# Order of products and fillers in two attentions and in the last feed-forward of a two-layer kernel, silu as one function, residual sums of the last tiles moved

## The chip, the cores and the metric

The kernel runs on one core of one Trainium2 chip. A core has TensorE (PE, matrix products into PSUM), VectorE (DVE), ScalarE (ACT), GpSimd (POOL) and SyncE (SP), which here issues the transfers. Each engine runs its own list of instructions in order; they wait for each other by semaphores. PSUM has eight banks of 512 fp32 columns, and a bank can be written again only when its reader is through. The metric is the device time of one execution in microseconds (us), median of several runs; less is better. The profile shows one execution and, slice by slice, the clock granted to TensorE as a share of full speed: 1.0 is 2.4 GHz, 0.5 is 1.2 GHz.

## What is computed

Two layers over x (4 batches of 256 tokens of 128 numbers), each an attention to a context and a feed-forward part, each with layer norm ahead and a residual sum behind:

```python
x = x + mha16x8(layernorm(x), ctx, Wq, Wk, Wv, Wo)          # 16 heads of 8
x = x + ffn0(layernorm(x))    # weights merged per batch from 8 task matrices by a gate; gelu
x = x + attn16x64(layernorm(x), ctx + 128 memory keys and values)   # 16 heads of 64
x = x + ffn1(layernorm(x))    # router, top 2 of 8

# ffn1, with cw the routing weights of a token
hid = silu(x @ Wg) * (x @ Wu)                       # 4 experts of 64
routed = sum_e cw[e] * (hid[e] @ Wd[e]) + (cw[4] + cw[6]) * x + cw[7] * relu(x)
out = routed + causal_conv4(x)
```

All of it is fp32 but for the products that only find row maxima for the softmax, which run in bf16.

## The kernel before

The 1024 tokens are 8 tiles of 128 (two to a batch). All that TensorE does is a list of units made by `schedule()`: a unit is a kind, a key, the PSUM banks it writes and the engines that read it (`"a"` ScalarE, `"v"` VectorE). The same list sets the order of TensorE, ScalarE and VectorE; each engine walks through it and takes the units that concern it. `small` gives a unit the next bank of a ring, `two` and `double` two banks, `step` none; `place` puts a list of them. So a unit that is added, left out or moved also changes the banks of those behind it, and thereby whom they wait for.

The kinds that the change touches:

- First attention, per batch `b` and set `g` of four heads: `a0` (bf16 scores, of which VectorE takes row maxima, lines 1499), `t0` (transposes the maxima of a batch; VectorE adds them to the queries, line 1508), `s0` (scores, exponentials on ScalarE), `o0` (context products), `d0` (sums of the exponentials; VectorE divides, line 1520), `w0` (output product). `qd` and `xt0` make queries of later batches. The loop in lines 196 to 212 places maxima two or three units ahead of the scores, then the entries of the table `dense`, then `o0`. `s0` of a batch needs `t0`'s sum of that batch.
- `v1` and `k1` are values and keys of the second attention, independent of x; they are spread over the first attention and what follows.
- `warm` are fillers: two products of 512 columns (four passes in the trace, `psum<-gwide`) whose result nobody reads.
- First feed-forward: `gc`, `mb` (gate), `m1`, `m2` (merging of the weights, four units each of 16 passes), `u1` (first layer, two units a batch, gelu on ScalarE), `y1` (second layer), `xt2` (transposes after the norm), `q1` (queries of the second attention).
- Second attention: `a1` (bf16 maxima, line 1574; two units per pair of heads), `parts1` and `t1` (maxima split in two bf16 parts, transposed, copied), `s1`, `o1`, `w1`. The list `beside` holds what stands between the maxima of batch 0. From there 32 score groups `s1` follow, with the maxima of the next batch between them, and the last feed-forward of earlier batches from the tables `finishing` and `ends`.
- Last feed-forward, per tile `t`: `gu` (gate and up products; ScalarE takes tanh(x/2) of the gate half, line 1219), `swish` (VectorE: (tanh + 1) times gate, line 1624, then times up, line 1627), `weigh` (times the routing weights, line 1636; their inverse carries the factor 1/2), `ht` (transposes, copied by ScalarE, line 1226), `f3` (output product and, in the last batch, two identity products that add the residual parts `through`), `cv` (convolution of the last batch), `xt3`, `rt`, `route`, `gates` (router), `pass`.
- `table` makes ScalarE load the function table of gelu or of exp ahead of its first use.

Of the kernel before, what the change touches and what calls it, by code (L numbers as in the profile page):

```python
# [91 lines left out]
def schedule():  # L92
# [135 lines left out]
    warm(2)  # L228
# [6 lines left out]
    small("v1", (3, 0), "a", wide)  # L235
# [5 lines left out]
    warm(2)  # L241
# [6 lines left out]
    for k in range(4):  # L248
        small("m2", (k,), "v", wide)
# [4 lines left out]
    small("v1", (3, 1), "a", wide)  # L254
# [72 lines left out]
    at_slot(31, ("relu", (2,), "A"), ("ht", (4,), "a"))  # L327
# [42 lines left out]
    place([("xt3", (B - 1,), "a"), ("f3", (t,), "v"), ("rt", (B - 1,), "a"), ("route", (B - 1, 0), ""),  # L370
           ("route", (B - 1, 1), ""), ("f3", (t + 1,), "v")], everything)
# [1352 lines left out]
```

## Time and profile before

| | us |
|---|---|
| median of 3 runs | 357.48 |
| lowest and highest | 357.05, 358.5 |
| the profiled execution, whole | 358.58 |
| its span, first to last instruction | 356.5 |
| TensorE busy in the span | 330.9 (93%) |
| VectorE busy | 213.3 (60%) |
| ScalarE busy | 172.0 (48%) |
| GpSimd busy | 131.9 (37%) |

The stages in the span: first attention to about 106, first feed-forward to about 143, maxima of the second attention to about 167, its score groups to about 332, the end from there. The weights have all come in before 40, and TensorE waits for no transfer after that. A timeline row is a run of like instructions: start, us from its first start to its last end, engine, line, what it writes and reads, shape, how many, and in brackets how long the engine was idle ahead of it and who ended that ("issue" where the profile shows no one). Matmuls are pipelined: the next group starts a little before the end of the one ahead. An fp32 product is two passes, and the count is that of passes.

### The profile page before, as it was taken

How to read it: one execution, taken by the hardware profiler on the slowest of the kernel's cores; microseconds unless marked ns; L12 is line 12 of the kernel's file. 1: busy time of each engine (PE TensorE's matmuls, PEld its weight loads, DVE VectorE, ACT ScalarE, POOL GpSimd, SP SyncE). 2: the span in 40 equal slices, each digit the busy share in tenths (PEclk: the TensorE clock that was granted, in tenths of full speed). 3: DMA queues.
4: the chain of work that ended last, by engine and by line, in shares of the span. 5: the costliest groups of instructions: out<-in, count | busy, mean ns of one | idle time of the engine just before them, and what ended most of it. 6: DMA issues, size and time to landing. Idle time of an engine off the chain costs nothing.

```text
span 356.5 us, 7361 instructions
## 1 busy us (share of the span) xinstructions
PE 330.9 (93%) x2792; PEld 214.7 (60%) x2792; DVE 213.3 (60%) x401; ACT 172.0 (48%) x296; POOL 131.9 (37%) x162
## 2 busy tenths in 40 slices
PE   8989888899999999897999999999998989998966
PEld 4555444455566897454566666766654767665644
DVE  1979578784233342779544474564597566548864
ACT  3246456667864014425555556445754327364113
POOL 7711302020202002224555567545462665686020
PEclk9999899999999999999999999999999999999999
DMA  5896200002010000001000102001010021002000
GB/s 163 346 425 231 65 17 1 2 2 61 17 43 3 0 2 1 3 14 45 2 2 4 59 4 61 3 1 62 24 40 2 4 59 32 1 3 82 10 7 22
DMA packets 14114, 17.13 MB, mean 48 GB/s; under 512 B 3841, under 2 KB 12417, under 8 KB 13441
## 3 DMA queue, kind: packets, MB, share of 16 engines
q1 hardware_dynamic: 14080, 16.67, 13.7%
q8 instruction: 23, 0.38, 0.4%
q14 instruction: 11, 0.08, 0.1%
HBM read 15.50 MB, written 1.11 MB: 47 GB/s over the span
## 4 chain that ended last, share of the span: by engine, by line
PE 77%; DVE 18%; issue 3%; POOL 1%; ACT 0%; DVEq 0%; POOLq 0%
PE psum L656 74%; DVE nm L1499 4%; DVE neg_max L1574 4%; DVE rden L1520 1%; PE psum L680 1%; DVE rden L1601 1%; DVE stats L1389 1%; DVE xn L1401 1%; DVE cw_sum L1435 1%; POOL rstd L1253 1%; DVE late_sb L1624 1%; PE psum L963 1%; DVE r_q L1432 1%; PE psum L737 1%; DVE late_sb L1627 0%
## 5 line engine op out<-in xcount | busy, mean ns | idle before, releaser
L1574 DVE TENSOR_REDUCE neg_max<-psum 128x2 f32<-128x768 f32 x64 | 60.1, 956 | 43.0 <-PE psum L656 42.9
L1159 ACT ACTIVATE r_p<-psum 128x1536 f32<-128x1536 f32 x32 | 46.4, 1451 | 44.4 <-PE psum L656 44.3
L656 PE MATMUL psum<-r_q,r_ko 64*128 64x256 f32 x384 | 53.6, 376 | 0.0
L656 PE MATMUL psum<-r_p,r_v 128*32 128x256 f32 (+1 forms) x512 | 52.0, 397 | 0.0
L1252 POOL TENSOR_SCALAR veps<-mv 128x2 f32<-128x2 f32 x16 | 3.7, 229 | 130.1 <-DVE mv L1392 130.1
L1499 DVE TENSOR_REDUCE nm<-psum 128x2 f32<-128x512 f32 x64 | 39.6, 685 | 8.2 <-PE psum L656 8.1
L656 PEld LDWEIGHTS psum<-r_q,r_ko 64*128 64x128 f32 x384 | 42.4, 187 | 2.5
L1354 POOL TENSOR_TENSOR late_sb<-r_p 128x512 f32<-128x512 f32 x21 | 27.3, 1299 | 42.6 <-ACT r_p L1159 34.4
L1093 ACT ACTIVATE r_p<-psum 128x1024 f32<-128x1024 f32 x32 | 31.0, 1021 | 17.1 <-PE psum L656 17.1
L656 PEld LDWEIGHTS psum<-r_p,r_v 128*32 128x32 f32 (+1 forms) x512 | 23.0, 125 | 23.4 <-issue 12.0
L656 PE MATMUL psum<-nmt,r_w 64*128 64x512 bf16 (+1 forms) x128 | 32.8, 323 | 0.0
L656 PE MATMUL psum<-r_ko 32*128 32x256 f32 (+1 forms) x384 | 27.2, 352 | 3.7 <-issue 3.2
L1355 POOL TENSOR_TENSOR late_sb<-late_sb,r_p 128x512 f32<-128x512 f32 x21 | 27.2, 1295 | 1.6
L656 PEld LDWEIGHTS psum<-r_ko 32*128 32x128 f32 (+1 forms) x384 | 17.9, 153 | 14.7 <-issue 11.3
L656 PE MATMUL psum<-r_ko,r_q 64*128 64x384 bf16 x128 | 21.3, 335 | 5.9 <-DVE neg_max L1574 5.2
L1354 POOL TENSOR_TENSOR nm<-r_p 128x512 f32<-128x512 f32 x10 | 12.8, 1280 | 20.1 <-ACT r_p L1159 15.4
L656 PE MATMUL psum<-xt,r_w 128*64 128x256 f32 x128 | 19.7, 394 | 0.0
L656 PE MATMUL psum<-gwide 128*128 128x512 f32 x32 | 18.1, 693 | 1.3 <-POOL gwide L1239 1.3
L656 PE MATMUL psum<-r_p 128*64 128x256 f32 x128 | 19.2, 379 | 0.0
L656 PE MATMUL psum<-ctx_sb,r_w 128*64 128x256 f32 (+1 forms) x96 | 18.9, 385 | 0.1
L656 PEld LDWEIGHTS psum<-r_ko,r_q 64*128 64x128 bf16 x128 | 6.6, 93 | 20.5 <-issue 10.3
L1293 POOL TENSOR_TENSOR x_sb<-x_sb,rows_sb 128x128 f32<-128x128 f32 x32 | 14.1, 465 | 13.0 <-DVE xn L1401 9.9
(164 smaller groups left out, 552.9 us busy)
## 6 DMA issues: line engine op xcount, KB each, us to landing
r_q<-in_tw SPq DMA_DIRECT2D x4, 1024.0 KB, 15.8
r_q<-inverse_rows SPq DMA_DIRECT2D x24, 128.0 KB, 3.0
late_sb<-in_late SPq DMA_DIRECT2D x1, 1484.0 KB, 10.5
r_ko<-in_mem_k SPq DMA_DIRECT2D x4, 256.0 KB, 4.0
rows_sb<-in_rows SPq DMA_DIRECT2D x1, 836.0 KB, 7.0
r_w<-in_wv SPq DMA_DIRECT2D x1, 512.0 KB, 11.3
r_w<-in_wk SPq DMA_DIRECT2D x1, 512.0 KB, 15.2
r_w<-in_wq SPq DMA_DIRECT2D x1, 512.0 KB, 19.7
```

Source lines behind the costliest of these rows:

```text
L656: return nc.tensor.matmul(o, w, m, start=start, stop=stop, skip_group_check=True)
L680: mm = nc.tensor.transpose(bank(o, slice(t * P, (t + 1) * P)), xn[:, b * TB + t, :], ident)
L737: mm = nc.tensor.transpose(bank(o, slice(qt * P, (qt + 1) * P)), nm0[:, nm_buffer(b, part), qt, :], ident)
L963: mm = nc.tensor.transpose(bank(o, slice(c * P, (c + 1) * P)), hid[t % 2][:, c * P:(c + 1) * P], ident)
L1093: nc.scalar.activation(p0[:, n % 4].rearrange("p j k s -> p j (k s)"), psum[:, o:o + 2, :], ACT.Exp, scale=float(DK0) ** -0.5).then_inc(se ...
L1159: nc.scalar.activation(p1[:, n % 2], scores1, ACT.Exp, scale=float(DK1) ** -0.5).then_inc(sem("s1_read_a"), 1)
L1252: then(nc.gpsimd.tensor_scalar(veps[:, t], mv[:, t, 1], EPS, None, ALU.add))
L1293: ins = nc.gpsimd.tensor_tensor(xb[layer][:, t, :], xs[layer][:, t, :], row(key), ALU.add)
L1354: then(nc.gpsimd.tensor_tensor(to, tokens[:, :, 0, :], tokens[:, :, 1, :], ALU.add))
L1355: nc.gpsimd.tensor_tensor(to, to, p1[:, pair % 2, 2 * TB:, :], ALU.add).then_inc(sem("key_sum_ready"), 1)
L1499: signal(nc.vector.tensor_reduce(nm0[:, nm_buffer(b, 1 if b == 0 and u >= 4 else 0), :, row_:row_ + 1], bank(index["a0", (b, u)][1][j]).re ...
L1574: signal(nc.vector.tensor_reduce(neg_max1[:, b % 2, qt, :, c], psum[:, o:o + 2, 0:keys], AX.X, ALU.max, negate=True), kind)
```

## The change

Six things change, all but two by the order of the units:

1. Sets (0,3), (1,3), (2,3) of the first attention: `t0` of the next batch moves behind one `o0` group (and in (0,3) with `qd` behind both).
2. Sets (1,1), (2,1), (3,1): the first entry of `dense`, a `v1` or `k1` product, goes ahead of the last maxima unit.
3. The fillers ahead of `xt1(3)` become `v1(3,0)` and `v1(3,1)`; the place of the former behind `gc` is taken by `k1(1,4)` and `k1(1,5)`. The fillers ahead of `u1(0)` go, and `m2(0)` moves there. `u1(3)` moves from the maxima of the second attention to directly behind `u1(2)`.
4. `ht(4)` moves from the slot of the last score group to behind `o1` of the group ahead of it. The fillers of the end move from behind `ht(5)` to behind `w1(3)`, ahead of `swish(5)`.
5. For the tiles 5, 6 and 7 ScalarE takes silu of the gate half as one function, with its table loaded ahead of `gu(5)`, and VectorE multiplies once (times 2, times up) instead of twice.
6. The identity products of the last two tiles leave `f3` and become a unit of their own, `rest`: `rest(6)`, `ht(6)`, `rest(7)`, `f3(6)`, `ht(7)`, `f3(7)` instead of `ht(6)`, `ht(7)`, `f3(6)`, `f3(7)` with the identity products inside.

```diff
-        (0, 3): [("xt0", (3,), "a"), ("t0", (1, 2), "v"), ("qd", (3,), "a")],
+        (0, 3): [("xt0", (3,), "a")],
...
+    last_maxima = {(1, 3): [("t0", (2, 2), "v")], (2, 3): [("t0", (3, 2), "v")]}
+    behind = {(0, 3): [("t0", (1, 2), "v"), ("qd", (3,), "a")]}
...
         scores(b, g)
+        ready = 1 if b and g == 1 else 0
+        place(dense[b, g][:ready], narrow0)
         for key in due[-1:]:
             two("a0", key, "v", narrow0)
-        place(dense[b, g], narrow0)
+        place(dense[b, g][ready:], narrow0)
         if g:
             small("o0", (b, g - 1), "a", narrow0)
+        place(last_maxima.get((b, g), ()), narrow0)
         if g == SETS - 1:
             small("o0", (b, g), "a", narrow0)
+        place(behind.get((b, g), ()), narrow0)
...
-    warm(2)
+    for j in range(2):
+        small("v1", (3, j), "a", wide)
     small("xt1", (B - 1,), "a", wide)
...
-    small("v1", (3, 0), "a", wide)
+    for c in range(4, 6):
+        small("k1", (1, c), "a", wide)
     small("mb", (), "v", wide)
...
-    warm(2)
+    small("m2", (0,), "v", wide)
...
     u1(0)
-    for k in range(4):
+    for k in range(1, 4):
         small("m2", (k,), "v", wide)
     u1(1)
     small("y1", (0,), "v", wide)
     u1(2)
     step("norm", (2, 0))
-    small("v1", (3, 1), "a", wide)
+    u1(3)
...
     beside = [
-        [("u1", (3, 0), "a")],
-        [("u1", (3, 1), "a"), ("xt2", (1,), "a")],
+        [],
+        [("xt2", (1,), "a")],
...
+    step("table", (2,), "a")
     small("gu", (t + 1,), "av", (2, 3, 4, 5))
     small("w1", (B - 1,), "v", narrow1[::3])
+    warm(2)
     place([("swish", (t + 1,), ""), ("weigh", (t + 1,), ""), ("norm", (3, B - 1), ""), part("pass", B - 2),
-           ("ht", (t + 1,), "a")], everything)
-    warm(2)
...
-    place([("ht", (t,), "a"), ("swish", (t + 1,), ""), ("weigh", (t + 1,), ""), ("ht", (t + 1,), "a")],
-          everything)
-    for i in range(TB):
-        step("f3", (t + i,))
+    step("rest", (t,), "-")
+    place([("ht", (t,), "a"), ("swish", (t + 1,), ""), ("weigh", (t + 1,), "")], everything)
+    step("rest", (t + 1,), "-")
+    step("f3", (t,))
+    small("ht", (t + 1,), "a", everything)
+    step("f3", (t + 1,))
...
+                    if t < late_tiles:
+                        ins = nc.scalar.activation(gu_t[t % 2], bank(o, slice(0, 256)), ACT.Tanh, scale=0.5)
+                    else:
+                        ins = nc.scalar.activation(gu_t[t % 2], bank(o, slice(0, 256)), ACT.Silu)
+                    ins.then_inc(sem("gu_read_a"), 1)
...
+                    if t >= late_tiles:
+                        signal(nc.vector.scalar_tensor_tensor(w, gt, 2.0, bank(o, slice(256, 512)), ALU.mult,
+                                                              ALU.mult), "gu")
+                        continue
```

TensorE at the end of set (0,3) of the first attention, before. `xn` is transposed by `xt0(3)`, `nm` by `t0`; `xt,early_sb` is `qd(3)`, `r_p,r_v` are the two `o0` groups, `r_ko` the maxima and scores of the next batch:

```order
L680 MATMUL psum<-early_sb,xn 128x128 [waits xn_ready,early_loaded,a0_read_v]
L680 MATMUL psum<-early_sb,xn 128x128
L737 MATMUL psum<-early_sb,nm 128x128 [waits a0_read_v]
L737 MATMUL psum<-early_sb,nm 128x128
L656 MATMUL psum<-xt,early_sb 128x256 [waits xt0_read_a,a0_read_v]
L656 MATMUL psum<-r_p,r_v 32x256 [waits s0_read_a,a0_read_v]
L656 MATMUL psum<-r_p,r_v 32x256 x7
L656 MATMUL psum<-r_p,r_v 32x256 [waits s0_read_a,xt0_read_a]
L656 MATMUL psum<-r_p,r_v 32x256 x7
L656 MATMUL psum<-r_ko 128x256 [waits q0_spread_2,k0_spread_2,qd_read_a,t0_read_v]
L656 MATMUL psum<-r_ko 128x256 x3
L656 MATMUL psum<-r_ko 128x256 [waits t0_read_v,s0_read_a]
```

The same place after the change:

```order
L691 MATMUL psum<-early_sb,xn 128x128 [waits xn_ready,early_loaded,a0_read_v]
L691 MATMUL psum<-early_sb,xn 128x128
L667 MATMUL psum<-r_p,r_v 32x256 [waits s0_read_a,a0_read_v]
L667 MATMUL psum<-r_p,r_v 32x256 x7
L667 MATMUL psum<-r_p,r_v 32x256 [waits s0_read_a,a0_read_v]
L667 MATMUL psum<-r_p,r_v 32x256 x7
L748 MATMUL psum<-early_sb,nm 128x128 [waits a0_read_v]
L748 MATMUL psum<-early_sb,nm 128x128
L667 MATMUL psum<-xt,early_sb 128x256 [waits xt0_read_a]
L667 MATMUL psum<-r_ko 128x256 [waits q0_spread_2,k0_spread_2,o0_read_a]
L667 MATMUL psum<-r_ko 128x256 x3
L667 MATMUL psum<-r_ko 128x256 [waits t0_read_v,s0_read_a]
```

Both `o0` groups stand ahead of `t0` and `qd` now, and the transposes are the last but one thing ahead of the next batch.

TensorE where the second attention begins, before: `ident_bf,nm_part` is `t1(0)`, the three `r_ko,r_q` are the first maxima units of batch 1, `nmt,r_w` opens the first score group:

```order
L865 MATMUL psum<-ident_bf,nm_part 128x128 [waits ident_ready,nm_part1_ready]
L865 MATMUL psum<-ident_bf,nm_part 128x128
L656 MATMUL psum<-r_ko,r_q 128x384 [waits k1_read_a,q1_read_a,mem_k_loaded]
L656 MATMUL psum<-r_ko,r_q 128x384
L656 MATMUL psum<-r_ko,r_q 128x384 [waits k1_read_a,q1_read_a,mem_k_loaded,t1_read_v,o0_read_a]
L656 MATMUL psum<-r_ko,r_q 128x384
L656 MATMUL psum<-r_ko,r_q 128x384 [waits k1_read_a,q1_read_a,mem_k_loaded,a1_read_v]
L656 MATMUL psum<-r_ko,r_q 128x384
L656 MATMUL psum<-nmt,r_w 128x256 [waits t1_read_v,a1_read_v,pick_max_ready,q1_read_a]
```

After:

```order
L876 MATMUL psum<-ident_bf,nm_part 128x128 [waits ident_ready,nm_part1_ready,k1_read_a]
L876 MATMUL psum<-ident_bf,nm_part 128x128
L667 MATMUL psum<-r_ko,r_q 128x384 [waits k1_read_a,q1_read_a,mem_k_loaded,t1_read_v,o0_read_a]
L667 MATMUL psum<-r_ko,r_q 128x384
L667 MATMUL psum<-r_ko,r_q 128x384 [waits k1_read_a,q1_read_a,mem_k_loaded,a1_read_v]
L667 MATMUL psum<-r_ko,r_q 128x384
L667 MATMUL psum<-r_ko,r_q 128x384 [waits k1_read_a,q1_read_a,mem_k_loaded,a1_read_v]
L667 MATMUL psum<-r_ko,r_q 128x384
L667 MATMUL psum<-nmt,r_w 128x256 [waits t1_read_v,q1_read_a,pick_max_ready,a1_read_v]
```

The order of the units is the same, but the ring has moved on: the first unit now has the banks (6, 7) that the second had, and with them its wait for `t1_read_v`; the second and third share banks 0 and 1.

TensorE behind `w1(3)` (`r_w,r_ko`), before: `L963` is `ht(5)`, `gwide` the fillers, `L680` is `xt3(3)`:

```order
L656 MATMUL psum<-r_w,r_ko 128x128
L963 MATMUL psum<-early_sb,r_w 128x128 [waits hid_ready,gu_read_v,gu_read_a]
L963 MATMUL psum<-early_sb,r_w 128x128
L656 MATMUL psum<-gwide 128x512 [waits w1_read_v]
L656 MATMUL psum<-gwide 128x512
L680 MATMUL psum<-early_sb,xn 128x128 [waits xn_ready,o1_read_v]
```

After:

```order
L667 MATMUL psum<-r_w,r_ko 128x128
L667 MATMUL psum<-gwide 128x512 [waits gwide_ready,gu_read_v,gu_read_a]
L667 MATMUL psum<-gwide 128x512
L974 MATMUL psum<-early_sb,r_w 128x128 [waits hid_ready,o1_read_v]
L974 MATMUL psum<-early_sb,r_w 128x128
L691 MATMUL psum<-early_sb,xn 128x128 [waits xn_ready,ht_read_a]
```

The fillers stand first and take a bank last used by `gu(5)`, so they wait for its readers (`gu_read_v`, `gu_read_a`).

## Rows read from the trace of the kernel before

**Rows 1.** The chain that ended last, shares of the span by engine (page).
```profile
PE 77%; DVE 18%; issue 3%; POOL 1%; ACT 0%; DVEq 0%; POOLq 0%
```

**Rows 2.** Timeline of TensorE, end of set (0,3): `t0`, two `o0` groups, next batch.
```profile
41.23 0.60 PE L737 MATMUL psum<-early_sb,nm 128*128 128x128 f32 x2 [1.45 <-DVE nm L1499]
...
42.62 2.95 PE L656 MATMUL psum<-r_p,r_v 128*32 128x256 f32 x32
45.50 1.61 PE L656 MATMUL psum<-r_ko 32*128 32x256 bf16 x24
```

**Rows 3.** Window 41.30:44.70: length, busy time by engine, granted clock, DMA share, GB/s.
```profile
41.30:44.70 3.40, 3.40 (x24) 1.66 (x28) 1.22 (x1) 0.55 (x2) 0.00 (x0) 0.50 0.11 39
```

**Rows 4.** Timeline of VectorE at the same place: maxima, then the sum.
```profile
37.40 3.68 DVE L1499 TENSOR_REDUCE nm<-psum 128x2 f32<-128x512 f32 x6 [1.56 <-PE psum L656]
41.87 1.22 DVE L1508 TENSOR_TENSOR r_ko<-r_ko,psum 128x1024 f32<-128x1024 f32 x1 [0.79 <-PE psum L737]
```

**Rows 5.** Timeline of TensorE, sets (1,1), (1,3) and (2,3).
```profile
51.56 0.40 PE L656 MATMUL psum<-r_ko 32*128 32x256 bf16 x4 [1.07 <-issue]
...
53.07 0.61 PE L656 MATMUL psum<-late_sb,r_ko 128*128 128x128 f32 x4
...
61.30 0.41 PE L737 MATMUL psum<-early_sb,nm 128*128 128x128 f32 x2 [1.11 <-DVE nm L1499]
61.64 1.93 PE L656 MATMUL psum<-r_p,r_v 128*32 128x256 f32 x32
...
80.60 0.41 PE L737 MATMUL psum<-early_sb,nm 128*128 128x128 f32 x2 [0.20 <-DVE nm L1499]
```

**Rows 6.** Timeline of VectorE, set (1,1): maxima behind the division.
```profile
51.37 2.48 DVE L1499 TENSOR_REDUCE nm<-psum 128x2 f32<-128x512 f32 x4
```

**Rows 7.** Timeline of TensorE: fillers, `u1(0)`, the four `m2` steps.
```profile
121.33 1.94 PE L656 MATMUL psum<-gwide 128*128 128x512 f32 x4
123.10 1.89 PE L656 MATMUL psum<-xt,r_p 128*128 128x256 f32 x8
124.83 7.25 PE L656 MATMUL psum<-gdiag,r_q 128*128 128x64 f32 x64
```

**Rows 8.** Timeline of TensorE: first half of `u1(3)`.
```profile
143.80 1.13 PE L656 MATMUL psum<-xt,r_p 128*128 128x256 f32 x4
```

**Rows 9.** Timeline of VectorE: residual sum of `y1(2)`; first maxima of batch 1.
```profile
152.39 0.42 DVE L1565 TENSOR_TENSOR x_sb<-psum,x_sb 128x256 f32<-128x256 f32 x1 [1.16 <-PE psum L656]
...
166.74 2.69 DVE L1574 TENSOR_REDUCE neg_max<-psum 128x2 f32<-128x768 f32 x3
```

**Rows 10.** Timeline of TensorE: third maxima unit of batch 1.
```profile
167.80 0.35 PE L656 MATMUL psum<-r_ko,r_q 64*128 64x384 bf16 x2 [0.60 <-DVE neg_max L1574]
```

**Rows 11.** Timeline of TensorE, the end: `ht(5)`, `xt3`, `ht(6)`, last output sum.
```profile
342.53 0.41 PE L963 MATMUL psum<-early_sb,r_w 128*128 128x128 f32 x2 [2.76 <-DVE r_w L1636]
...
344.50 0.38 PE L680 MATMUL psum<-early_sb,xn 128*128 128x128 f32 x2
...
350.60 0.41 PE L963 MATMUL psum<-early_sb,r_w 128*128 128x128 f32 x2 [0.30 <-DVE r_w L1636]
...
353.56 0.61 PE L656 MATMUL psum<-late_sb,r_w 128*128 128x128 f32 x4
```

**Rows 12.** Timeline of VectorE: product behind a division, `swish(5)`, second half of `swish(6)`.
```profile
331.86 0.42 DVE L1602 TENSOR_TENSOR r_ko<-psum,rden 128x256 f32<-128x256 f32 x1
...
340.96 0.39 DVE L1624 SCALAR_TENSOR_TENSOR late_sb<-r_w,psum 128x256 f32<-128x256 f32 x1
...
349.45 0.42 DVE L1627 TENSOR_TENSOR late_sb<-late_sb,psum 128x256 f32<-128x256 f32 x1
```

**Rows 13.** Timeline of ScalarE: tanh of `gu(5)`.
```profile
336.24 0.38 ACT L1219 ACTIVATE r_w<-psum 128x256 f32<-128x256 f32 x1 [5.17 <-PE psum L656]
```

**Rows 14.** Groups of ScalarE: loads of tables (busy us, mean ns; idle before).
```profile
L1147 ACT ACT_TABLE_LOAD x2 | 2.6, 1283 | 0.0
```

**Rows 15.** Window over the maxima of the second attention, columns as in rows 3.
```profile
143.30:167.80 24.50, 20.60 (x136) 11.90 (x137) 19.62 (x37) 10.19 (x23) 7.67 (x13) 1.00 0.08 22
```

More of the change, by code:

```diff
@@ L260, in schedule @@
     beside = [
-        [("u1", (3, 0), "a")],
-        [("u1", (3, 1), "a"), ("xt2", (1,), "a")],
+        [],
+        [("xt2", (1,), "a")],
         [("y1", (2,), "v")],
-        [("norm", (2, 2), ""), ("k1", (1, 4), "a")],
+        [("norm", (2, 2), "")],
         [("xt2", (2,), "a"), ("y1", (3,), "v")],
-        [("norm", (2, 3), ""), ("k1", (1, 5), "a"), ("k1", (1, 6), "a")],
+        [("norm", (2, 3), ""), ("k1", (1, 6), "a")],
         [("xt2", (3,), "a"), ("k1", (1, 7), "a")],
@@ L326, in schedule @@
     at_slot(30, ("route", (2, 1), ""), part("gates", 2), *gate_up(4), ("weigh", (4,), ""), ("f3", (3,), "v"))
-    at_slot(31, ("relu", (2,), "A"), ("ht", (4,), "a"))
+    at_slot(31, ("relu", (2,), "A"))
     def nothing_ahead(n):
@@ L364, in schedule @@
     t = NT - 2 * TB
+    step("table", (2,), "a")
     small("gu", (t + 1,), "av", (2, 3, 4, 5))
     small("w1", (B - 1,), "v", narrow1[::3])
+    warm(2)
     place([("swish", (t + 1,), ""), ("weigh", (t + 1,), ""), ("norm", (3, B - 1), ""), part("pass", B - 2),
-           ("ht", (t + 1,), "a")], everything)
-    warm(2)
-    place([("xt3", (B - 1,), "a"), ("f3", (t,), "v"), ("rt", (B - 1,), "a"), ("route", (B - 1, 0), ""),
-           ("route", (B - 1, 1), ""), ("f3", (t + 1,), "v")], everything)
+           ("ht", (t + 1,), "a"), ("xt3", (B - 1,), "a"), ("f3", (t,), "v"), ("rt", (B - 1,), "a"),
+           ("route", (B - 1, 0), ""), ("route", (B - 1, 1), ""), ("f3", (t + 1,), "v")], everything)
     t = NT - TB
@@ L504, in xattn_ffn_kernel @@
         mb1 = sb("mb1", [P, FC, B])
-        table_row = sb("table_row", [P, 2])
+        table_row = sb("table_row", [P, 3])
         key_sum = [late_sb[:, PACK["w1"][1] + i * 2 * S:PACK["w1"][1] + (i + 1) * 2 * S].rearrange(
@@ L555, in bank @@
             return psum[parts_, n, cols]
+        late_tiles = NT - TB - 1
         groups = [(b, half) for b in range(B) for half in range(2) if group_duos(b, half)]
@@ L973, in cv, with rest @@
                 return mm
+            def rest(o, t):
+                pe.wait_ge(sem("through_ready"), t - NT + TB + 1)
+                for i in (t, t - NT + TB):
+                    matmul(bank(o, slice(0, D)), ident, xs[2][:, i, :], start=False, stop=False)
             def f3(o, t):
@@ L978, in f3 @@
                     matmul(bank(o, slice(0, D)), conv[:, t * P:(t + 1) * P], ident, stop=False)
-                else:
-                    pe.wait_ge(sem("through_ready"), t - NT + TB + 1)
-                    for i in (t, t - NT + TB):
-                        matmul(bank(o, slice(0, D)), ident, xs[2][:, i, :], start=False, stop=False)
                 pe.wait_ge(sem("ht_read_a"), t + 1)
@@ L1010, in _ @@
                 if not banks:
+                    if kind == "rest":
+                        rest(index["cv", key][1][0], *key)
                     if kind == "f3":
@@ L1218, in _ @@
                         act.wait_ge(sem("gu_read_v"), t - 1)
-                    nc.scalar.activation(gu_t[t % 2], bank(o, slice(0, 256)), ACT.Tanh,
-                                         scale=0.5).then_inc(sem("gu_read_a"), 1)
+                    if t < late_tiles:
[3 more added lines that the diff above has]
+                    ins.then_inc(sem("gu_read_a"), 1)
                 elif kind == "ht":
@@ L1622, in _ @@
                     dve.wait_ge(sem("gu_read_a"), t + 1)
-                    then(nc.vector.scalar_tensor_tensor(w, gt, 1.0, bank(o, slice(0, 256)), ALU.add, ALU.mult))
                     if t >= 2:
                         dve.wait_ge(sem("hid_ready"), t - 1)
+                    if t >= late_tiles:
+                        signal(nc.vector.scalar_tensor_tensor(w, gt, 2.0, bank(o, slice(256, 512)), ALU.mult,
+                                                              ALU.mult), "gu")
+                        continue
+                    then(nc.vector.scalar_tensor_tensor(w, gt, 1.0, bank(o, slice(0, 256)), ALU.add, ALU.mult))
                     signal(nc.vector.tensor_tensor(w, w, bank(o, slice(256, 512)), ALU.mult), "gu")
```

4 lines of the change are left out of this document (2 added, 2 removed), and 4 rows, old and new, of the table dense.

## The prediction

> **What bounds the kernel now.** I read the chain of work that ended last first: 77% of it is TensorE, 18% VectorE, and no transfer [rows 1]. So time is gained where TensorE has nothing to issue, or issues what nobody needs, and given back where VectorE becomes the later one. Then I read TensorE's timeline for idle time, and beside it those of VectorE and ScalarE for what had ended by then. Times below are the profile's clock; a step "gives" what the next step of the chain starts earlier.
>
> **Part 1, first attention.** At the end of set (0,3) TensorE waits 1.45 us for the last score maxima before it can transpose them (`t0`), and only then issues `qd` and two groups of context products (`o0`), which need no maxima [rows 2]. These two groups take 2.88 us from start to the next start (42.62 to 45.50); a pair later takes 1.93 [rows 2, 5]. The reason stands in the windows: the granted clock is 0.50 from 41.30 to 44.70, the lower of the two levels (1.2 GHz), right after that wait [rows 3]. The order now is `o0`, `o0`, `t0`, `qd`. The maxima run from 37.40 to 41.08, six of 0.61 [rows 4]. The bank of the first `o0` is read at 39.85, so it issues at 40.0 and ends at 41.0; the second runs to 42.0 at full clock; `t0` is done at 42.45 instead of 41.8. VectorE's sum takes 1.22 [rows 4] and ends at 43.67, and the scores of the next batch, which wait for it, start at 43.8 instead of 45.50 + 0.26 = 45.76. That gives **2.0**. What is late next is this sum: `t0` is later than it could be by the groups put ahead of it. Were the clock still halved there, the groups would take 1.44 each and the gain were 1.0; above 2.7 nothing can go, since the maxima end at 41.08 and transposes, sum and their hand-overs follow (41.08 + 0.14 + 0.45 + 1.22 + 0.13 = 43.0).
>
> In sets (1,1) and (2,1) a value product (`v1`) goes ahead of the last maxima product, which had waited 1.07 at 51.56 for VectorE's division [rows 5]. But the banks move too: the maxima product now takes a bank that VectorE reads first at 51.37 + 0.61 = 51.98 [rows 6]. It issues at 52.12, and `w0` behind it waits for the second read, 52.59 + 0.14 = 52.73, where it began at 53.07 [rows 5]. So a wait of 1.07 gives only 0.34.
>
> In set (1,3) one `o0` goes ahead of `t0`, which waited 1.11 [rows 5]. The maxima ended 0.14 ahead of it, at 61.16, and now 0.34 earlier, at 60.8; `t0` ends at 61.35, the sum of 1.22 at 62.57, and the scores start at 62.7 instead of 63.77 (two groups of 0.94 behind 61.64, and 0.26): 1.07 with the 0.34 in it. In set (2,3) `t0` waited only 0.20 [rows 5]. There `o0` in front delays it from 80.60 - 0.34 to 80.87, the sum ends at 82.5, and the scores start at 82.65 instead of 82.81 (80.94 and two groups): 0.16 of the 0.34 is left. Together part 1 gives 1.96 + 1.07 + 0.16 = **3.2** (1.8 if the clock still falls or `o0` waits for ScalarE's exponentials, at most 3.8 if the banks of (1,1) don't bite). After 83 nothing changes until 107, and TensorE is the chain there.
>
> **Part 2, between the attentions.** The first pair of fillers becomes two `v1` products, four passes of the same size: 0. The product behind `gc` becomes two `k1` products: 0 within 0.1. The pair ahead of `u1(0)` goes; it stood from 121.33 to 123.10 [rows 7]. One of the four `m2` steps (7.25 us, 1.8 each [rows 7]) moves into its place, which also covers VectorE's last read of `m1`. So `u1(1)` and `y1(0)` come **1.77** earlier: all other matmuls stay, these 4 go.
>
> Then the two `u1(3)` steps and two `k1` leave the stretch of maxima (143 to 166). The first half of `u1(3)` stood at 143.80 with 1.13 [rows 8], the second behind the next product's maxima; each took TensorE about 1 us. They now fill TensorE behind `u1(2)`, where it had issued a `v1` and waited. With them gone `y1(2)` starts when VectorE has read the fourth maximum; VectorE, which waited 1.16 for `y1(2)` at 152.39 [rows 9], is at this step 3.0 earlier, 1.25 more than the 1.77. From there the stretch is VectorE's, without idle but for the wait for `y1(3)`, so the rest of the removed TensorE work gives nothing.
>
> Against it stands a bank exchange at its end. Before, the first maxima product of batch 1 has banks 0 and 1 and needs nothing, so VectorE goes from its copy straight to three reads from 166.74 [rows 9]; the third product, at 167.80, waited for the first of them, and the first score group follows it [rows 10]. Now the first product takes 6 and 7 and waits for the copy, the second takes 0 and 1, and the third waits for the read of the second. Counted from the copy's end, VectorE starts its read 0.47 later, and the score group waits for two reads instead of one, 0.87 more: -1.36. Part 2: 1.77 + 1.25 - 1.36 = **1.66** (0.4 if leaving the stretch brings nothing, 3.0 if the exchange costs nothing). The score groups of the second attention keep their order and the units whose banks they reuse, so their 144 us shift as a block.
>
> **Part 3, the end.** `ht(4)` waited for VectorE; moved behind `o1`, it leaves that wait open, but the last `o1` needs a division whose product ends at 331.86 + 0.42 = 332.28 [rows 12], where TensorE stands today: 0. The new table load is the size of the two others, 1.28 [rows 14], and lies in ScalarE's idle 5.17 ahead of 336.24 [rows 13]: 0; its next functions come from the same table, no other load follows in the order. If silu took longer than the 0.38 of tanh there, VectorE's routing, which ends behind it, would cover that.
>
> The pair of fillers moves ahead of `ht(5)`. TensorE is idle 2.76 to 342.53 [rows 11], so the fillers seem free there. But their bank is now that of `gu(5)`: they wait for the one silu product that VectorE has at 340.96 + 0.39 [rows 12]. They issue at 341.5, take 1.77 as in [rows 7], `ht(5)` 0.25, and `xt3` starts at 343.5 instead of 344.50: **1.0**, where a free bank would give 1.5.
>
> Behind it each of two tiles loses a VectorE product of 0.42 plus 0.04 [rows 12], so behind the 1.0 the second weighting ends 1.9 earlier. TensorE, free at 350.30 before (350.60 less 0.30 [rows 11]), is so at 349.2 to 349.3, issues the residual sums of 0.45 and `ht(6)` at once, the first output sum at 350.6, `ht(7)` at 351.04, and after ScalarE's copy the last sum at 351.98 instead of 353.56 [rows 11]: 1.58 in all. Part 3: **1.58** (1.0 to 2.1: whether the two copies are waited for).
>
> **Sum.** 3.2 + 1.66 + 1.58 = 6.44 us. The profiled execution took 358.58, its span 356.5 and 2.08 around it; the change makes its span 350.1 and its time 352.1. It lies 1.1 above the median of the three runs, 357.48, to which I apply the same difference: 351.0.
>
> **Rivals.** (a) A phase of half clock as in [rows 3] stays at set (0,3) or comes elsewhere. It cost 3.4 us at half speed, about 1.6: 352.6. For it: TensorE is emptier in the stretch of maxima and waits before the fillers. Against it: the wait of 2.76 at 342.53 did not lower the clock [rows 11]. Chance 0.17.
>
> (b) The stretch of maxima doesn't shorten, the exchange of banks still costs: part 2 gives 0.4, 352.3. For it: VectorE already is the chain in half of it. Chance 0.10.
>
> (c) Products put into waits wait themselves: part 1 gives nothing, part 2 0.4: 355.5 to 356, no difference one can measure. For it: 1.07 turned into 0.34 above. Chance 0.04.
>
> (d) Slower. In the stretch 143.3 to 167.8 TensorE is busy 20.6 of 24.5 us [rows 15]; 3 of them leave, with the waits for VectorE left. If the clock fell there and stayed at 1.2 GHz, the other 17.6 would be 35.2 in 21.4 us: +13.8, 364.8. It decides from about 12 us at half clock, when 8.2 are lost. Against it: before, each such wait is under a microsecond and the clock stays full. Chance 0.03.
>
> The Trainium skill, page "TensorE: Matmul & The Clock Gate", Part 1, says that the gate sets the clock by how busy TensorE has been recently. By that rule taking fillers away and leaving waits is what makes (d), with 364.8 where the sum has 351.0; the trace bears it out only in part, since of two waits the shorter (1.45) was followed by half clock and the longer (2.76) was not.
>
> (e) More: neither banks of (1,1) nor the exchange cost anything: 349.4. Chance 0.06.
>
> The forecast itself has 0.60. The range 349.3 to 353.5 holds it, (a), (b) and most of (e), and the bounds of the parts, which won't all fall on one side. A measurement of this kernel can tell 0.5%, 1.8 us. Faster by more: 0.60 + 0.17 + 0.10 + 0.06 = 0.93; within: 0.04; slower: 0.03.
>
> **What would show it.** Part 1: no wait of over 0.3 ahead of `o0` at 40, granted clock 1.00 from 41 to 45, a wait of 0.6 to 0.8 ahead of the scores at about 43.8. Part 2: no `gwide` matmul between 20 and 330; the maxima stretch some 22 us instead of 24.5, with VectorE idle about once; two reads ahead of the first score group. Part 3: fillers that wait for VectorE's product and start 1.7 after `w1`; the span's last sum 8.5 after `xt3` instead of 9.1. Wrong would be a granted clock of 0.50 anywhere behind 10 us, or a second attention (score groups of batches 0 to 3) longer than before.

## The result, and the profile after

| | before | after |
|---|---|---|
| median of 20 executions each | 358.26 | 354.43 |
| lowest and highest | 356.57, 361.48 | 353.56, 359.38 |
| the profiled execution, whole | 358.58 | 353.56 |
| its span | 356.5 | 351.8 |

The ratio is 0.9913, 95% interval 0.9894 to 0.9932: the kernel is faster by 3.1 us (2.4 to 3.8); the two medians are 3.8 apart. The forecast was 351.0 with a range that ended at 353.5, so the sign was right and the gain about half of what was forecast.

The chain of the kernel after, by engine (page), has less VectorE than [rows 1] and now some transfers (DMA, and SPq, which is SyncE issuing them):

```profile
PE 77%; DVE 14%; issue 3%; DMA 2%; ACT 1%; SPq 1%; POOL 1%; DVEq 0%; POOLq 0%
```

**First attention.** TensorE's timeline at the places of [rows 2] and [rows 5] (start, duration, what; in brackets the idle time ahead):

```profile
38.78 0.44 PE L691 MATMUL psum<-early_sb,xn 128*128 128x128 f32 x2
39.37 2.10 PE L667 MATMUL psum<-r_p,r_v 128*32 128x256 f32 x32 [0.16 <-DVE nm L1516]
41.40 0.44 PE L748 MATMUL psum<-early_sb,nm 128*128 128x128 f32 x2
...
42.99 1.74 PE L667 MATMUL psum<-r_ko 32*128 32x256 bf16 x24 [0.72 <-DMA r_ko<-dense_rows]
...
50.32 0.71 PE L667 MATMUL psum<-late_sb,r_ko 128*128 128x128 f32 x4
...
58.66 0.41 PE L748 MATMUL psum<-early_sb,nm 128*128 128x128 f32 x2
59.00 1.07 PE L667 MATMUL psum<-r_p,r_v 128*32 128x256 f32 x16
60.01 2.04 PE L667 MATMUL psum<-r_ko 32*128 32x256 bf16 x24
...
79.84 1.27 PE L667 MATMUL psum<-r_ko 32*128 32x256 f32 x16 [0.40 <-DVE r_ko L1525]
```

The two `o0` groups start at 39.37 and take 2.10 together, where they took 2.88 behind the wait. The granted clock is 1.00 there. New in the row at 42.99 is a wait of 0.72 for a transfer. The queries of batch 2 are written to memory and read back, as the chain of waits shows (start, duration, what):

```profile
36.69 2.59 DMA dense_rows<-r_w
...
40.29 2.45 DMA r_ko<-dense_rows
```

They are back at 42.74; in the kernel before nothing waited for them. It costs nothing here, since the scores behind it wait for the sum of the maxima, which ends at 43.10: `xt0(3)` to the `v1` product behind the scores is 5.88, as in the kernel `p1` below, which doesn't wait for the transfer.

**Between the attentions.** The fillers are gone. But the window of the maxima stretch has what no window but [rows 3] had before, a granted clock at the lower level, 0.52 as the mean of the window (columns as in [rows 3], the clock third from the end):

```profile
142.72:146.10 3.38, 3.38 (x17) 1.67 (x16) 2.47 (x4) 0.86 (x2) 0.00 (x0) 0.52 0.02 5
```

TensorE's timeline tells what came ahead of it, and further on the exchange of banks that [rows 10] answers to:

```profile
122.11 5.47 PE L667 MATMUL psum<-gdiag,r_q 128*128 128x64 f32 x48
...
141.53 0.35 PE L667 MATMUL psum<-r_ko,r_q 64*128 64x384 bf16 x2 [1.55 <-DVE neg_max L1591]
...
145.15 1.54 PE L667 MATMUL psum<-r_p,r_q 128*128 128x128 f32 x8
...
164.80 0.35 PE L667 MATMUL psum<-r_ko,r_q 64*128 64x384 bf16 x2 [1.73 <-DVE neg_max L1591]
```

and VectorE's, for [rows 9]:

```profile
144.94 1.82 DVE L1591 TENSOR_REDUCE neg_max<-psum 128x2 f32<-128x768 f32 x2 [0.91 <-PE psum L667]
148.06 0.42 DVE L1582 TENSOR_TENSOR x_sb<-psum,x_sb 128x256 f32<-128x256 f32 x1 [1.30 <-PE psum L667]
...
162.88 1.82 DVE L1591 TENSOR_REDUCE neg_max<-psum 128x2 f32<-128x768 f32 x2 [0.48 <-PE psum L667]
```

A granted clock of 0.50 behind 10 us was the prediction's own sign of being wrong. Where `u1(3)` had stood TensorE waits 1.55. Then the first eight passes of `y1(2)` take 1.54 instead of the 1.06 of the next eight. VectorE still waits 1.30 for `y1(2)` (148.06), where it waited 1.16 before.

**The end**, TensorE's timeline for [rows 11]:

```profile
338.35 1.96 PE L667 MATMUL psum<-gwide 128*128 128x512 f32 x4 [1.67 <-issue]
340.15 0.38 PE L974 MATMUL psum<-early_sb,r_w 128*128 128x128 f32 x2
340.36 0.38 PE L691 MATMUL psum<-early_sb,xn 128*128 128x128 f32 x2
...
348.76 0.71 PE L667 MATMUL psum<-late_sb,r_w 128*128 128x128 f32 x4 [0.47 <-ACT r_w L1243]
```

The wait of 1.67 has no releaser in this row; in the kernel `x_fill1` below the same wait is 1.72 and ended by VectorE's `late_sb`, the silu product.

Where the 4.80 between the two last output sums (353.56, 348.76) come from:

| place | forecast | trace of after against before |
|---|---|---|
| up to `xt0(3)` (39.35, 38.78) | 0 | 0.57 |
| set (0,3) | 2.0 | 1.94 |
| sets (1,1) to (2,3) | 1.2 | 0.35 |
| fillers ahead of `u1(0)` | 1.77 | 1.74 |
| `u1(3)` and `k1` out of the maxima | 1.25 | 0 |
| exchange of banks | -1.36 | -1.39 |
| the end | 1.58 | 1.71 |
| rest (small steps between) | 0 | -0.12 |

The 0.57 isn't the change's: in the profiles of all kernels below `xt0(3)` starts anywhere from 38.19 to 39.51. The first theory was then: three terms stand, the emptied stretch gave nothing because the clock fell there, part 1 was sized too high.

**How the executions spread.** Executions of one kernel differ by how long TensorE ran at half clock, and their mean granted clock tells it. At 0.995 of a span of 356 some 3.6 us were at 0.50, one phase like [rows 3]; at 0.998 and above there was none to speak of. Of the kernel before, run beside the experiments on three chips, 13 of 54 executions had none (median 356.34), 30 had one (358.20) and 11 more (360.35). Of the kernel after, 10 of 20 had one (0.994 or 0.995, median 354.15), 9 more (356.58) and one none; that one took 354.43, no less than those with one phase, and the runs don't show why. So the profiled execution of before, with its one phase, is typical, but the phase is no fixed part of the kernel. The profiled execution of after is the fastest of its 20 and lies 0.87 below their median.

### The profile page after: what moved, and what is told of

It reads as the page before. It is cut to its first block, busy times and chain, and to the rows that moved or that the text cites. A ratio compares the mean times of both kernels' runs of the same rounds, so it can differ in the third digit from the quotient of the medians.

```text
span 351.8 us, 7340 instructions
## 1 busy us (share of the span) xinstructions
PE 327.6 (93%) x2784; PEld 213.1 (61%) x2784; DVE 212.0 (60%) x398; ACT 173.4 (49%) x298; POOL 132.2 (38%) x162
## 4 chain that ended last, share of the span: by engine, by line
PE 77%; DVE 14%; issue 3%; DMA 2%; ACT 1%; SPq 1%; POOL 1%; DVEq 0%; POOLq 0%
PE psum L667 75%; DVE neg_max L1591 4%; DMA dense_rows<-r_w 2%; DVE rden L1537 2%; PE psum L691 1%; DVE nm L1516 1%; SPq L617 1%; DVE rden L1618 1%; DMA r_ko<-dense_rows 1%; DVE xn L1418 1%; DVE cw_sum L1452 1%; DVE stats L1406 1%; ACT r_p L1107 1%; DVE r_q L1449 1%; PE psum L974 1%
## 5 line engine op out<-in xcount | busy, mean ns | idle before, releaser
L667 PE MATMUL psum<-gwide 128*128 128x512 f32 x24 | 14.0, 715 | 3.0 <-issue 1.7
```

Of the source, the lines that this page charges most:

```text
L667: return nc.tensor.matmul(o, w, m, start=start, stop=stop, skip_group_check=True)
```

## The experiments

Twelve kernels, in three groups of four (`p1` to `x_ring`, `b_fill` to `x_u1`, `p13` to `x_end`), each group on its own chip beside the kernel before. The theory to begin with (A in the expectations): the parts' gains stand as in the table above and add up, and only the emptied stretch lost its term to the clock. The rivals: the forecast's own sums (B), and phases that appear elsewhere in executions that the two profiles don't show (C).

**Each part alone.** `p1`, `p2`, `p3` are the kernel before with the edits of part 1 (points 1 and 2 of the change), part 2 (point 3) and part 3 (points 4 to 6).

> Part 1 alone (first attention), on the kernel before. Theory A, read from the changed kernel's trace: the scores after set (0,3) start 1.9 earlier, sets (1,1) and (2,1) give 0.24 and nothing, (1,3) about 0.4, so 2.3 us in all, 356.0 where the kernel before has 358.3, with no stretch of granted clock 0.50 left in the trace. Rival B (the forecast): 3.2 us, 355.1. Rival C (half clock elsewhere in many executions): under 1.5 us, over 356.8, with a stretch at 0.50 somewhere else.

Measured: ratio 1.0013 (0.9984 to 1.0041), median 357.8: no gain at all. Rival C came closest. Of the 12 executions 2 had the clock at 1.00 throughout (356.56) and 7 one phase (357.65). The profiled one had none, so it doesn't show where the phase went. At full clock part 1 is worth 0.66 in the traces (below), which the two executions do not show either: those of the kernel before without a phase have 356.34.

> Part 2 alone (between the attentions), on the kernel before. Theory A: the fillers give 1.75, the bank exchange takes 1.4, and the emptied stretch of maxima gives nothing because the granted clock falls to 0.50 there for about 3 us after a wait of 1.5; in sum 0.3 to 0.4, no difference to measure (358.0). In some executions the low clock lasts longer, and the kernel is up to 1 us slower than before. Rival B (the forecast): 1.66 us, 356.6. The stretch at 0.50 of set (0,3) stays in either case.

Measured: ratio 1.0068 (1.0030 to 1.0106), median 359.99: slower by 2.4 us, worse than either theory. The phase that was expected to stay at set (0,3) is not in its trace. In all 9 executions the clock was 0.990 or below. The profiled one has three phases, in the emptied stretch (twice as long as the others), behind the exchange of banks and at the end (windows of `p2`, columns as in [rows 3]):

```profile
142.80:149.80 7.00, 6.55 (x29) 4.54 (x30) 3.90 (x5) 0.86 (x2) 0.00 (x0) 0.51 0.01 2
166.80:170.30 3.50, 3.20 (x18) 2.94 (x20) 1.16 (x2) 0.00 (x0) 0.00 (x0) 0.51 0.02 5
344.20:347.80 3.60, 3.60 (x11) 2.20 (x10) 0.73 (x2) 0.38 (x1) 0.48 (x2) 0.53 0.00 0
```

At set (0,3) its timeline of TensorE has the wait of [rows 2], and this time no phase behind it:

```profile
40.85 0.41 PE L739 MATMUL psum<-early_sb,nm 128*128 128x128 f32 x2 [1.45 <-DVE nm L1501]
```

> Part 3 alone (the end, silu), on the kernel before. Theory A and the forecast agree: 1.6 to 1.7 us, 356.6, with fillers that wait 1.7 for the silu product and no fall of the clock. Rival C: the fillers that now come after a wait do not hold the clock in many executions, and under 1.0 us is left.

Measured: ratio 0.9927 (0.9896 to 0.9958), median 355.45, a gain of 2.6, more than either theory. Five of 12 executions had no phase (354.20, 2.1 under the 356.34 of the kernel before), five had one (356.03). The profiled one has it at set (0,3). Here the fillers' bank is free, since the ring stands elsewhere, and TensorE's timeline shows what that is worth:

```profile
335.70 3.73 PE L659 MATMUL psum<-r_w,r_ko 128*128 128x128 f32 x32
339.27 1.88 PE L659 MATMUL psum<-gwide 128*128 128x512 f32 x4
341.74 0.41 PE L966 MATMUL psum<-early_sb,r_w 128*128 128x128 f32 x2 [0.58 <-DVE r_w L1649]
342.94 0.41 PE L683 MATMUL psum<-early_sb,xn 128*128 128x128 f32 x2 [0.79 <-DVE xn L1410]
```

From `w1` to `xt3` it is 7.24, in the kernel after 7.41 (332.95 to 340.36), before 8.46.

The parts alone give 0, -2.4 (slower) and 2.6, in sum nothing, and together 3.1 to 3.8. They are not additive, so a fixed cost per wait can't be all there is.

**The exchange of banks.** `x_ring` is the kernel after with

```diff
-        double("a1", (1, 0, qt), "v", (0, 1, 6, 7))
+        double("a1", (1, 0, qt), "v", (6, 7, 0, 1))
```

> The changed kernel with one edit: the first two maxima products of batch 1 in the second attention have their banks swapped (the first takes 0 and 1, the second 6 and 7, as before the change). Theory A: the third product waits for one read instead of two, and the first score group comes 1.4 us earlier than in the changed kernel: 353.0 where that has 354.4, a gain of 5.2 to 5.3 over the kernel before. Rival D: the first product then waits for ScalarE's copy out of bank 0, so nothing is gained: 354.4.

Measured: ratio 0.9879 (0.9841 to 0.9916), median 353.27. In its trace VectorE goes on 0.31 after the start of its copy (162.50 to 162.81) and the third unit starts 1.37 after it:

```profile
162.50 0.29 DVE L1609 COPY nmt<-psum 128x256 bf16<-128x256 bf16 x1 [0.41 <-PE psum L876]
162.81 2.69 DVE L1591 TENSOR_REDUCE neg_max<-psum 128x2 f32<-128x768 f32 x3
```

The third unit, in TensorE's timeline:

```profile
163.87 0.35 PE L667 MATMUL psum<-r_ko,r_q 64*128 64x384 bf16 x2 [0.63 <-DVE neg_max L1591]
```

In the kernel after it is 2.70 (162.10 to 164.80). The exchange costs 1.33 in the traces, 1.44 between the medians of the executions with one phase (354.15, 352.71); rival D fell. The intervals of the two ratios overlap a little. The phase in the stretch is still there (window of `x_ring`), and none of the 6 executions had the clock at 1.00:

```profile
142.90:146.40 3.50, 3.50 (x16) 1.53 (x15) 2.54 (x4) 0.86 (x2) 0.00 (x0) 0.51 0.02 5
```

**The emptied stretch.** `x_fill1` and `x_fill2` are `x_ring` with one or two filler products ahead of the unit that waits; `x_u1` is `x_ring` with `u1(3)` back in its place (the `v1` product that stood behind `u1(2)` stays away):

```diff
         if c + 2 < pairs:
             small("q1", (0, c + 2), "a", wide)
+        if c == 0:
+            for _ in range(1):          # x_fill2: range(2)
+                fill(6)                 # one "warm" unit in bank 6; the ring doesn't move
```

> The changed kernel with its banks swapped back (first two maxima products of batch 1) and one filler product in the emptied stretch of maxima, ahead of the product that waits 1.57 us. Theory E: the remaining wait is 0.7, the clock stays at 1.00 there, no phase at 0.50 in the trace, and the time is 1.5 to 1.8 less than without the filler: 351.3. Rival F: the stretch is too empty as a whole, the clock falls at a later wait: 353.2.

> As the kernel with one filler product, but with two in a row (1.77 us), which cover the wait of 1.57 whole. Theory E: no phase at 0.50, the maxima product is 0.2 late and VectorE waits 0.2 for it: 351.5. Rival F: 353.2.

> The changed kernel with its banks swapped back and the two u1(3) steps (1 us each) back in the stretch of maxima, where they stood before the change. Theory E: the clock stays at 1.00; the third weight step y1(2) comes when VectorE is already waiting, as before, which costs up to 1.25, and the phase that cost 1.5 to 1.8 is gone: 351.5 to 352.9. Rival G: u1(3) costs nothing there and the phase is all there is: 351.3, as with one filler product. Rival F: 353.2.

Measured, as ratio and median: `x_fill1` 0.9811 (0.9775 to 0.9848), median 351.45; `x_fill2` 0.9814, 351.75; `x_u1` 0.9848 (0.9806 to 0.9889), 352.45. In each, 5 of 6 executions had the clock at 1.00 (medians 351.38, 351.41, 352.37). The fillers ran on another chip than `x_ring`, but the kernel before was no faster there (358.29, beside 357.88) and had a phase as often (14 of 17 executions, 18 of 26). Added work made the kernel faster: by 1.8 between the medians, by 1.3 between an execution with one phase (352.71) and one with none (351.38). The filler and the unit behind it in `x_fill1`, TensorE's timeline:

```profile
140.63 1.13 PE L674 MATMUL psum<-gwide 128*128 128x512 f32 x2
142.27 0.34 PE L674 MATMUL psum<-r_ko,r_q 64*128 64x384 bf16 x2 [0.51 <-DVE neg_max L1598]
```

VectorE's timeline of `x_fill1`, from the norm to the read of `y1(2)`:

```profile
140.69 0.60 DVE L1425 TENSOR_SCALAR xn<-x_sb,mv,rstd 128x128 f32<-128x128 f32 x2 [1.20 <-POOL rstd L1277]
141.21 5.36 DVE L1598 TENSOR_REDUCE neg_max<-psum 128x2 f32<-128x768 f32 x6
147.67 0.42 DVE L1589 TENSOR_TENSOR x_sb<-psum,x_sb 128x256 f32<-128x256 f32 x1 [1.10 <-PE psum L674]
```

And its window where the kernel after had a granted clock of 0.52:

```profile
143.41:146.80 3.39, 3.23 (x26) 2.28 (x25) 3.16 (x4) 0.86 (x2) 0.00 (x0) 1.00 0.02 5
```

VectorE's timeline of `x_u1` at the same place:

```profile
140.54 0.60 DVE L1417 TENSOR_SCALAR xn<-x_sb,mv,rstd 128x128 f32<-128x128 f32 x2 [1.20 <-POOL rstd L1269]
141.06 3.54 DVE L1590 TENSOR_REDUCE neg_max<-psum 128x2 f32<-128x768 f32 x4
145.50 1.82 DVE L1590 TENSOR_REDUCE neg_max<-psum 128x2 f32<-128x768 f32 x2 [0.90 <-PE psum L666]
148.49 0.42 DVE L1581 TENSOR_TENSOR x_sb<-psum,x_sb 128x256 f32<-128x256 f32 x1 [1.16 <-PE psum L666]
```

From the norm `xn` to the read of `y1(2)` it is 6.98 with the filler, 7.95 with `u1(3)` in the stretch and 8.09 in the kernel after (139.97 to 148.06). So leaving the stretch is worth 0.97 if the clock holds (0.99 between the medians of the executions without a phase, 351.38 and 352.37), and a phase at half clock takes all of it back. Rivals F and G fell. `x_u1` has a wait of its own ahead of `xt2(0)`, about as long as the one in the stretch, and no phase behind it (TensorE's timeline):

```profile
135.43 0.41 PE L690 MATMUL psum<-early_sb,xn 128*128 128x128 f32 x2 [1.52 <-DVE xn L1417]
```

**Where the phase of part 1 went.** `b_fill` is the kernel before with one filler product in the wait at set (0,3) and nothing else:

```diff
-        (0, 3): [("xt0", (3,), "a"), ("t0", (1, 2), "v"), ("qd", (3,), "a")],
+        (0, 3): [("xt0", (3,), "a"), ("fill", (6,), "-"), ("t0", (1, 2), "v"), ("qd", (3,), "a")],
```

> The kernel before with one added filler product (four passes, 0.88 us) between the transposes and the wait of 1.45 us at set (0,3), in a bank that VectorE has read by then. No other instruction moves. Theory E: 1.6 of the 2.0 us that part 1 was to bring at set (0,3) were a phase of granted clock 0.50, which follows the wait in about half to two thirds of the executions only; the filler shortens the wait and the clock stays at 1.00, so this kernel runs at 356.3 in nearly every execution, like part 1 alone in its executions without a phase. Rival F: the phase belongs to the place and not to the wait: the executions are spread as those of the kernel before, median 357.9.

Measured: ratio 0.9990 (0.9964 to 1.0017), median 358.18; 9 of 12 executions had one phase, one had more. The filler is one product, two passes in the trace and not the four of the expectation. Neither theory: the profile has the clock at 1.00 from 39 to 44, so the filler did its work there, and the phase stands at the end, behind a wait that [rows 11] has too, without a phase. TensorE's timeline of `b_fill`:

```profile
39.32 1.12 PE L662 MATMUL psum<-gwide 128*128 128x512 f32 x2 [0.16 <-DVE nm L1505]
...
340.21 0.49 PE L969 MATMUL psum<-early_sb,r_w 128*128 128x128 f32 x2 [2.76 <-DVE r_w L1642]
340.49 3.55 PE L662 MATMUL psum<-gwide 128*128 128x512 f32 x4
```

The window behind that wait of 2.76, columns as in [rows 3]:

```profile
340.21:343.70 3.49, 3.49 (x6) 1.51 (x7) 1.65 (x5) 0.38 (x1) 0.95 (x2) 0.53 0.00 0
```

The same four passes of the end's fillers took 1.88 in the kernel before. The theory formed from this: the kernel before has two places where the clock can fall, set (0,3) and the end; part 1 takes away the first and part 3 the second, and only both together give what each seemed to promise. `p13` is both parts without part 2, `p3_fill` part 3 with the filler of `b_fill` instead of part 1.

> Parts 1 and 3 together on the kernel before, without part 2. Part 1 alone was no faster than the kernel before, and in a kernel with a filler at set (0,3) the phase at 0.50 stood at the end instead (340.2 to 343.9). Theory E: the kernel before has two waits that a phase can follow, the 1.45 at set (0,3) and the 2.76 ahead of the end's fillers; taking away one leaves the phase at the other, taking away both leaves none. So this kernel runs with the clock at 1.00 in nearly every execution, at 356.3 - 0.7 - 2.1 = 353.5, a gain of 4.4 where part 1 alone gave 0 and part 3 alone 2.6. Rival H: the phase goes to a third place: 355.3 in most executions.

> Part 3 on the kernel before, with one filler product at set (0,3) instead of part 1. Theory E: as parts 1 and 3 together, both waits are gone for the clock, which stays at 1.00 in nearly every execution: 356.3 - 2.1 = 354.2 where part 3 alone had 355.45. Rival H: a phase in most executions, 355.5 or more.

Measured: `p13` ratio 0.9876 (0.9837 to 0.9914), median 353.69, as expected to 0.2; `p3_fill` 0.9892 (0.9857 to 0.9927), 354.5, against the 354.2 expected. In both 5 of 6 executions had the clock at 1.00 (353.67, 354.30). Rival H fell. With the clock at 1.00 on both sides part 1 is worth 0.6 over one filler product. Part of that may be another wait: in the profiled execution of `p3_fill` the maxima of the next batch wait for the transfer of the queries (TensorE's timeline), in that of `p13` only 0.52:

```profile
43.84 1.61 PE L665 MATMUL psum<-r_ko 32*128 32x256 bf16 x24 [1.12 <-DMA r_ko<-dense_rows]
```

**Two terms of their own.** `x_t23` is `x_fill1` with `t0` of set (2,3) back ahead of both `o0`, `x_end` is `x_fill1` with the end's fillers in bank 6:

```diff
-    last_maxima = {(1, 3): [("t0", (2, 2), "v")], (2, 3): [("t0", (3, 2), "v")]}
+    last_maxima = {(1, 3): [("t0", (2, 2), "v")]}
```

> The kernel with banks swapped back and one filler product in the stretch of maxima, and one edit of the change undone: at set (2,3) the transposes of the maxima stand ahead of both context products again. Theory: this edit of part 1 lost 0.2 instead of gaining 0.16, since the sum of the maxima now ends after the context products and the scores wait 0.40 for it: 351.2 where the kernel with one filler has 351.4, and the third value step of the first attention's end comes 0.2 earlier against the transposes at set (0,3). Rival (the forecast): 351.5, 0.16 later.

> The kernel with banks swapped back and one filler product in the stretch of maxima, with the end's two fillers in a free bank instead of the one that the silu product reads. Theory, from part 3 alone, whose fillers had a free bank: the fillers start at once, but the normalisation is late next, and xt3 comes only 0.17 earlier: 351.2. Rival (the forecast): 0.5 earlier, 350.9. Rival I: fillers too early leave a wait ahead of ht(5) and xt3 and the clock falls there in some executions: over 352.

Measured: `x_t23` ratio 0.9787 (0.9750 to 0.9825), median 350.74, the lowest of all, with the clock at 1.00 in 6 of 6; `x_end` 0.9809 (0.9771 to 0.9847), 351.26. The two and `x_fill1` can't be told apart by their intervals. Their traces show more, first TensorE's timeline of `x_t23` at set (2,3):

```profile
77.07 0.41 PE L755 MATMUL psum<-early_sb,nm 128*128 128x128 f32 x2 [0.20 <-DVE nm L1523]
77.41 1.93 PE L674 MATMUL psum<-r_p,r_v 128*32 128x256 f32 x32
79.28 1.16 PE L674 MATMUL psum<-r_ko 32*128 32x256 f32 x16
```

In `x_t23` the scores of batch 3 follow 2.21 after `t0` without a wait. From `xt1(1)` to the product behind these scores it is 3.87 (76.49 to 80.36), in `x_fill1` 4.36 (77.41 to 81.77), so the edit alone had lost 0.49. From `xt0(3)` to the last output product of the first attention (`w0(3)`) 0.27 of it is left (63.99 and 64.26), since in the profiled execution of `x_t23` the wait for the transfer of the queries is longer (1.06 and 0.22) and costs 0.21. In `x_end` the last output sum comes 15.62 after `w1` (330.53 to 346.15), in the kernel after 15.81: 0.19.

## Why the prediction was wrong

**The step that failed first: a phase at half clock in one profile was counted as a fixed cost.** "That gives 2.0" for set (0,3) held in the trace, 1.94. But 1.6 of it is the phase of [rows 3]. In `p2`, where the same wait of 1.45 was not followed by one, `xt0(3)` to the next batch's first unit is 4.53 (38.96 to 43.49); in the kernel before it is 6.15. And it could not be booked as a gain by itself. About a quarter of the executions of the kernel before have no phase anyway, and taking the wait away (`p1`) or filling it (`b_fill`) left one phase in most executions. In `b_fill` it was at the end. Where the phase stood in the executions that were not profiled, and why one comes at the other wait when it stays away from the first, the runs don't show.

**The argument of rival (a) rested on one execution.** "The wait of 2.76 at 342.53 did not lower the clock": in `b_fill` and `p2` the same wait of 2.76 did. A row that shows the clock holding behind a wait shows one draw. What the runs allow to say is how often: with both waits left, 41 of 54 executions had a phase; with one of them gone or filled, 10 of 12 (`p1`), 10 of 12 (`b_fill`) and 7 of 12 (`p3`); with both gone or filled, and the stretch of maxima as it was, 3 of 18 (`p13`, `p3_fill`, `x_u1`).

**Leaving the stretch, 1.25 forecast, gave 0**, since it opened a wait of 1.55 and the clock fell behind it, in the trace of after, of `p2` and of `x_ring`. With a filler in that wait the term is 0.97. This is rival (a) and rival (b) at once. I had priced them apart, as if the clock fell or the stretch failed to shorten, at 352.6 and 352.3. They are one event, and its price is counted once: from the norm to the read of `y1(2)` the phase costs 1.1 (8.09 and 6.98). Rival (d) had the place right and the size wrong: the clock stayed down for 3.4 to 7 us, not for the whole stretch, so it ate its own term instead of making the kernel slower. `p2`, with three phases in its trace and without parts 1 and 3, was slower. The bound of (d) was mis-sized too: 12 us at half clock can lose 6 at most, not 8.2.

The Trainium skill, page "TensorE: Matmul & The Clock Gate", Part 1, says that the gate follows how busy TensorE has recently been. The runs agree as far as they go: one filler product in the stretch brought the median from 353.27 to 351.45 (each measured on a chip of its own), and the granted clock there from 0.51 to 1.00. No run shows more of the rule.

**Sets (1,1) to (2,3), 1.2 forecast, gave 0.35.** `p1` and `p2`, both at full clock here and counted from `xt0(3)`, tell them apart. Set (0,3) without its phase gave 0.19 for 0.35 up to the product behind its scores (the 1.94 ends ahead of them). Then (1,1) gave 0.26 for 0.34, and (1,3) 0.43 for 0.73, because the score groups now stand behind a wait for the sum and take 2.04 instead of 1.61. With 0.27 for 0.34 in (2,1) the gain of part 1 had grown to 1.15 by `xt1(1)` of set (2,3), and the edit of (2,3) took 0.49 of it, where my sum has 0.18. What is left is 0.66: 0.19 and, for these sets, 0.47, of which the table counts 0.12 under its 1.94. There `t0` had waited only 0.20. Moved behind `o0` it is late itself, the second `o0` (1.07) no longer covers the sum (1.22), and TensorE waits 0.40 at 79.84. I had the delay in my working, too small, and hid it under the gain of the sets ahead of it; by itself the edit was a loss, as `x_t23` shows.

**What held.** Fillers ahead of `u1(0)`: 1.74 for 1.77. The bank exchange: 1.39 in the trace and 1.33 in `x_ring` for 1.36 (the two steps named for it, 0.47 and 0.87, sum to 1.34), at a place that the diff doesn't touch. `v1` and `k1` pairs: 0.09 for 0. Table load: 1.28 beside other work. Part 3: 1.71 for 1.58, and the fillers wait 1.67 for the silu product as said. A free bank for them would give 0.17 to 0.19, not the 0.5 forecast: then `ht(5)` waits 0.58 for VectorE's weighting and `xt3` 0.79 for its norm. The second attention didn't change (0.09).

**The range** ended at 353.5, 0.9 short. Of the 3.4 between 351.0 and 354.43 the terms above are 1.4: 6.44 forecast, 5.02 measured between the two profiled executions (358.58 and 353.56). The other 2.0 is how the executions spread, for which the forecast had no term but a gain: it took off 1.1, because the profiled execution of before lay that far above the median of three (357.48), where it lies 0.3 above the median of 20 (358.26). The profiled execution of after lies 0.9 below its own median, since 9 of 20 executions had more than one phase. Two rivals with one cause, (a) and (b), belong into one case, priced once. And (e) by its own parts is 349.0 (351.0 - 1.36 - 0.6), not 349.4.

## What to carry to other kernels

Before a stretch at half clock in a profile is booked as a gain, ask how many executions have it: times that differ by 1.9 us in steps, with the mean granted clock beside them, tell it without a second trace. The median of three executions is too few to shift a forecast by. An edit that takes work out of TensorE's waits should be tried with one cheap filler in the wait that it opens, and edits that each take away one such wait should be timed together, since alone each may show nothing. Where units share a ring of banks, look at who held each bank before and after, for the step at the end of a moved stretch above all.

## What was not expected of the hardware

- A wait of 1.45 (set (0,3)) was followed by half clock in the trace of the kernel before and of `p3` and not in `p2`; a wait of 2.76 (the end) not in those of the kernel before and of `p1`, but in those of `p2` and `b_fill`; waits of 1.55 to 1.57 in the stretch of maxima in three of three traces; a wait of 1.52 ahead of `xt2(0)` not in that of `x_u1`. The length of a wait alone doesn't decide.
- Most phases are 3.4 to 3.5 us long, one in `p2` 7. One costs 1.9 us by the executions of the kernel before (356.34, 358.20), 1.6 by the traces of set (0,3) and 1.1 in the stretch of maxima, where TensorE also waits for VectorE.
- Outside the span the kernels with part 3 take 1.8 us and those without it 2.1 (353.56 - 351.8 and 358.58 - 356.5; `p3` 1.8, `p1`, `p2` 2.1). That makes part 3 worth 2.1 where the trace shows 1.7 to 1.9. The cause was not tried.
- In single executions of the kernel before, `p1`, `b_fill`, `x_fill1` and `x_fill2` (361.05 at a mean clock of 0.975 in `x_fill1`) the clock is low for much longer. Where, no profile shows.
- Which of the further places are at half clock in the 9 of 20 executions of the kernel after with 0.989 and less was not seen; the exchange of banks, as in `p2`, is one candidate.
